# Small attention of a language-model tower: LayerNorm statistics taken one block earlier, GpSimd's order of work changed, and the softmax reciprocal split in two

### Which function is being tuned?

```python
h = tok(x)                                    # embeddings, LayerNorm
h = h + attn0(_layernorm(h))
h = h + ffn0(_layernorm(h))
h = h + state_space(_layernorm(h))
h = h + L1_ffn(_layernorm(h), ...)            # the block below

def L1_ffn(x, ...):
    h = layernorm(x, ln1_g, ln1_b)            # so two LayerNorms on the same row
    q, k, v = (split into 8 heads of 16: h @ w + b)
    scores = einsum('bqhd,bkhd->bhqk', q, k) / sqrt(16)
    attn = softmax(scores, axis=-1)
    ctx = einsum('bhqk,bkhd->bqhd', attn, v)
    x = x + ctx @ wo + bo
    h2 = layernorm(x, ln2_g, ln2_b)
    return x + moe(h2, router, w1, b1, w2, b2)
```

### Which lines change?

On GpSimd the two root chains and the row work change places within a step: the row of block j+2 comes first, then the second LayerNorm's chain and rows (now a step later, at `par == 3` and for block j-7), then the residual addition, and the first LayerNorm's chain last. VectorE takes the first LayerNorm's statistics of block j+8 where it took those of j+7, and all engines run two steps more. VectorE's reciprocal reads 8 sums and writes 8 numbers, and a copy spreads them over the 128 columns that the reciprocal wrote before. Nothing is changed in TensorE's and ScalarE's instructions within a step.

```diff
-        router_sum, router_ctx = piece(MOE_E), piece(MOE_E)
+        router_sum, router_ctx, rinv1 = piece(MOE_E), piece(MOE_E), piece(HEADS)
...
-        D_STEPS = dict(first=-7, last=nb + 5, loop_from=8, loop_to=nb - 9, unroll=4)
+        D_STEPS = dict(first=-8, last=nb + 6, loop_from=8, loop_to=nb - 9, unroll=4)
...
+                if on(j + 2):
+                    wait(pool, d_n2, j + 3, own=True)
+                    pool.tensor_tensor(scaled[:, par % 2], n2[:, par % 2], ratio[:, at(j + 2)].broadcast_to([P, P]), ALU.mult)
+                    pool.drain()
+                    pool.tensor_tensor(named[:, at(j + 2), 0:P], scaled[:, par % 2].unsqueeze(1), ctx_bias.unsqueeze(1), ALU.add).then_inc(d_based, 1)
+                if par == 3 and on(j - 4):
+                    b = at(j - 7, 4)
+                    wait(pool, d_mv3, j - 3, own=True)
+                    pool.tensor_scalar(vc, mvc[:, :, 1], LN_EPS, None, ALU.add)
+                    pool.drain()
+                    pool.tensor_tensor(rsc, vc, neg_half[:].broadcast_to([P, 4]), ALU.pow)
...
+                    pool.drain().then_inc(d_rs3, 4)
...
+                if on(j - 7):
+                    k = (par + 1) % 4
+                    row = named[:, at(j - 7), 0:P]
+                    pool.drain()
+                    pool.tensor_tensor(shifted.unsqueeze(1), row, rsc[:, k:k + 1].unsqueeze(2).broadcast_to([P, 1, P]), ALU.mult)
+                    pool.drain()
+                    pool.tensor_tensor(row, shifted.unsqueeze(1), mrp[:, k:k + 1].unsqueeze(2).broadcast_to([P, 1, P]), ALU.subtract)
+                if on(j - 3):
+                    wait(pool, d_x2, j - 2, own=True)
+                    rows = H[:, at(j - 3), :]
+                    pool.tensor_tensor(rows, rows, named[:, at(j - 3), 0:P], ALU.add).then_inc(d_hadd, 1)
                 if par == 0 and on(j + 4):
                     b = at(j + 4, 4)
                     wait(pool, d_n2, j + 4, own=True)
                     wait(pool, d_mv1, j + 8, own=True)
...
                     pool.drain().then_inc(d_rs1, 4)
                     pool.tensor_tensor(ratio[:, b], s12, va2[:, :, 1], ALU.mult)
                     pool.drain()
-                if on(j + 2):
-                    wait(pool, d_n2, j + 3, own=True)
...
-                if on(j - 3):
-                    wait(pool, d_x2, j - 2, own=True)
...
-                if par == 2 and on(j - 3):
-                    b = at(j - 6, 4)
-                    wait(pool, d_mv3, j - 2, own=True)
...
-                if on(j - 6):
-                    k = (par + 2) % 4
...
...
                 if on(j - 1):
                     wait(dve, d_exp, 2 * j)
                     wait(dve, d_t3, j + 2)
-                    dve.reciprocal(rinv2[:, (par + 1) % 2].rearrange("p (h n) -> p h n", n=DK),
-                                   rsum2[:, (par + 1) % 2].unsqueeze(2).broadcast_to([P, HEADS, DK])).then_inc(d_rinv, 1)
+                    dve.reciprocal(rinv1, rsum2[:, (par + 1) % 2])
+                    dve.drain()
+                    dve.tensor_copy(rinv2[:, (par + 1) % 2].rearrange("p (h n) -> p h n", n=DK),
+                                    rinv1.unsqueeze(2).broadcast_to([P, HEADS, DK])).then_inc(d_rinv, 1)
...
-                if on(j + 7):
-                    k = (par + 3) % 4
-                    wait(dve, d_rs1, j + 7 - k, own=True)
-                    stats(sta[:, k], mva[:, k], H[:, at(j + 7), :]).then_inc(d_mv1, 1)
+                if on(j + 8):
+                    k = par % 4
+                    wait(dve, d_rs1, j + 8 - k, own=True)
+                    stats(sta[:, k], mva[:, k], H[:, at(j + 8), :]).then_inc(d_mv1, 1)
```

More of the change, by code:

```diff
@@ L645, in attend @@
             def attend(j, par):
+                if on(j + 2):
[10 more added lines that the diff above has]
+                    pool.drain()
+                    pool.tensor_tensor(mrp, rsc, mvc[:, :, 0], ALU.mult)
+                    pool.drain()
+                    pool.drain().then_inc(d_rs3, 4)
+                    pool.tensor_copy(rstd[:, b], rsc)
+                    pool.tensor_copy(mrstd[:, b], mrp)
+                if on(j - 7):
+                    k = (par + 1) % 4
+                    row = named[:, at(j - 7), 0:P]
+                    pool.drain()
+                    pool.tensor_tensor(shifted.unsqueeze(1), row, rsc[:, k:k + 1].unsqueeze(2).broadcast_to([P, 1, P]), ALU.mult)
+                    pool.drain()
+                    pool.tensor_tensor(row, shifted.unsqueeze(1), mrp[:, k:k + 1].unsqueeze(2).broadcast_to([P, 1, P]), ALU.subtract)
[3 more added lines that the diff above has]
+                    pool.tensor_tensor(rows, rows, named[:, at(j - 3), 0:P], ALU.add).then_inc(d_hadd, 1)
                 if par == 0 and on(j + 4):
@@ L659, in attend @@
                     pool.drain()
-                if on(j + 2):
-                    wait(pool, d_n2, j + 3, own=True)
-                    pool.tensor_tensor(scaled[:, par % 2], n2[:, par % 2], ratio[:, at(j + 2)].broadcast_to([P, P]), ALU.mult)
-                    pool.drain()
-                    pool.tensor_tensor(named[:, at(j + 2), 0:P], scaled[:, par % 2].unsqueeze(1), ctx_bias.unsqueeze(1), ALU.add).then_inc(d_based, 1)
-                if on(j - 3):
-                    wait(pool, d_x2, j - 2, own=True)
-                    rows = H[:, at(j - 3), :]
-                    pool.tensor_tensor(rows, rows, named[:, at(j - 3), 0:P], ALU.add).then_inc(d_hadd, 1)
-                if par == 2 and on(j - 3):
-                    b = at(j - 6, 4)
-                    wait(pool, d_mv3, j - 2, own=True)
[L672 to L680, removed]
-                if on(j - 6):
-                    k = (par + 2) % 4
[L683 to L687, removed]
             run_steps(pool, attend, **D_STEPS)
```

### What did one profiled run look like?

One profiled execution on the slowest core, in us unless ns is written; L12 is line 12 of the kernel. 1 busy time (PEld: TensorE's weight loads), 2 busy tenths in 40 slices (PEclk: granted clock), 3 DMA queues, 4 the chain that ended last, 5 costly groups with the idle time before them and its releaser, 6 DMA issues.

```text
span 2021.6 us, 43075 instructions
## 1 busy us (share of the span) xinstructions
PE 1612.2 (80%) x10623; PEld 1330.8 (66%) x10624; DVE 1356.8 (67%) x3805; ACT 1157.7 (57%) x3810; POOL 922.9 (46%) x1645
## 2 busy tenths in 40 slices
PE   4999999999998499999999577766676673307887
PEld 2999999999997377777777545544454452206776
DVE  6888888888886767777777556676676675303443
ACT  1666666666665277777777315666666673004554
POOL 2555555555553244444444202443444442474555
PEclk8999999999999599999999787888988886558999
DMA  6000000000000900000000000000000003013330
GB/s 192 1 0 0 0 0 0 0 0 0 0 0 3 157 1 1 0 0 0 0 0 1 6 0 1 12 10 5 10 10 10 5 12 94 28 32 46 48 46 17
DMA packets 53840, 37.90 MB, mean 19 GB/s; under 512 B 10496, under 2 KB 49564, under 8 KB 53556
## 3 DMA queue, kind: packets, MB, share of 16 engines
q1 hardware_dynamic: 41508, 30.99, 6.5%
q0 software_dynamic: 12272, 6.22, 2.3%
HBM read 22.00 MB, written 17.86 MB: 20 GB/s over the span
## 4 chain that ended last, share of the span: by engine, by line
PE 48%; DVE 15%; issue 11%; ACT 9%; DVEq 8%; POOLq 4%; POOL 3%; SPq 1%; DMA 1%; ACTq 0%
PE bank L287 18%; PE bank L1553 6%; PE bank L1577 6%; PE bank L1545 6%; ACT arena L1459 5%; PE bank L1585 3%; DVE small L1262 3%; ACT bank L1399 3%; DVE parts L1153 3%; POOL sorted_x L696 2%; PE bank L1739 2%; DVEq L1322 2%; DVE arena L1282 1%; POOLq L654 1%; DVEq L1285 1%
## 5 line engine op out<-in xcount | busy, mean ns | idle before, releaser
L287 PE MATMUL bank<-parts 128*128 128x512 f32 x2304 | 597.0, 404 | 15.6 <-DVE parts L1153 3.9
L287 PEld LDWEIGHTS bank<-parts 128*128 128x128 f32 x2304 | 415.9, 189 | 141.9 <-DVE parts L1153 60.9
L621 POOL TENSOR_TENSOR parts<-arena,parts 128x512 fp32r<-128x512 f32 x128 | 164.8, 1288 | 223.6 <-ACT parts L1392 223.6
L1399 ACT ACTIVATE bank<-bank,vecT 128x512 f32<-128x512 f32 x256 | 169.6, 662 | 108.9 <-PE bank L287 106.7
L1360 ACT ACTIVATE arena<-bank,small 128x128 f32<-128x128 f32 x512 | 180.3, 378 | 81.1 <-DVE small L1072 81.1
L1459 ACT ACTIVATE arena<-bank,small 128x128 f32<-128x128 f32 x512 | 182.7, 382 | 41.8 <-DVE small L1265 41.8
L708 POOL DMA_INDIRECT out<-arena x71 | 110.3, 1554 | 83.6 <-DVE arena L1338 80.2
L1164 DVE TENSOR_TENSOR bank<-bank,arena 128x512 f32<-128x512 f32 x128 | 89.3, 698 | 83.7 <-ACT bank L1399 83.6
L1367 ACT ACTIVATE arena<-bank 128x512 f32<-128x512 f32 x128 | 76.5, 598 | 113.6 <-PE bank L287 108.7
L1730 PE MATMUL bank<-arena 128*128 128x128 f32 x128 | 34.9, 360 | 124.4 <-ACT arena L1486 124.1
L1512 ACT ACTIVATE arena<-bank,arena 128x128 f32<-128x128 f32 x284 | 81.2, 369 | 85.6 <-PE bank L1806 85.6
(11 more groups left out here) (368 smaller groups left out, 3754.1 us busy)
## 6 DMA issues: line engine op xcount, KB each, us to landing
sorted_x<-empty SPq DMA_DIRECT2D x1, 4579.5 KB, 34.7
arena<-sorted_x SPq DMA_DIRECT2D x71, 64.5 KB, 1.8
out<-big SPq DMA_DIRECT2D x16, 256.0 KB, 2.3
wide<-ids_rows SPq DMA_DIRECT2D x3, 896.0 KB, 10.7
big<-in_L_ffn_w SPq DMA_DIRECT2D x1, 2048.0 KB, 9.7
con<-in_constants SPq DMA_DIRECT2D x1, 1681.5 KB, 8.6
out<-arena POOLq DMA_INDIRECT x71
sorted_x<-wide,arena POOLq DMA_INDIRECT x64, 2.3
```

Of the source, the lines that this page charges most:

```text
L287: last = eng.matmul(dst, lhs[a], rhs[b], start=start and k == 0, stop=stop and k == 2)
L621: pool.tensor_tensor(hid_lo[:, c % 4], hid[:, (c // 2) % 2], hid_hi[:, c % 4].bitcast(F32), ALU.subtract).then_inc(lo_even, 1)
L1399: act.activation(ring[c % 4][:], ring[c % 4][:], ACT.Gelu, bias=fb1[:, c:c + 1]).then_inc(gelu_done, 1)
```

### How fast was the old version?

| what | value |
|---|---|
| median of 3 runs | 2021.58 us (2020.64 to 2026.13) |
| the profiled execution | 2023.38 us, span of its core 2021.6 us |
| mean granted TensorE clock | 0.899 |
| busy over the whole span | PE 80%, VectorE (DVE) 67%, ScalarE (ACT) 57%, GpSimd (POOL) 46% |
| steady attention, 1358 to 1474 us (116 us) | PE 77.02 us, DVE 80.40, ACT 73.36, POOL 48.78; granted clock 0.87 |

### Faster or slower?

The edit saved 1.5% of the run time.

The changed kernel takes 1991.15 us (median of 4 runs, 1989.97 to 1992.70) against 2021.53 us for the kernel before (median of 4 runs), a ratio of 0.9846 with a 95% interval of 0.9829 to 0.9863. That is 30.4 us less, where about 41 were forecast. The mean granted TensorE clock is 0.914, against 0.899.

The account below looks back on a forecast made before the run. No engine is full; small attention's ring of TensorE, VectorE and ScalarE bounds, VectorE's part without slack. Gains of about 16 us (chain) and 25 us (reciprocal), about 41, give 1981 us, 8 times in 10 between 1966 and 1996.

Parts of the forecast that it names:

- the old wait goes: Small attention, every fourth step: VectorE no longer waits for GpSimd's row behind the root chain, 54.8 us in all before L1277.
- a new wait arises: VectorE waits for GpSimd's chain before the next batch's first statistic: 2.6 us new in each of 15 batches, 39 us.
- The net gain of the old wait that goes over the new one that comes: VectorE's waits for GpSimd's root chain, 54.8 us removed against 39 us added: about 16 us gained.
- forecast: 3.1 and 0.5: VectorE's first statistic of the next batch starts 3.1 us later; idle time ahead of the reciprocal covers 0.5 of it.
- The split reciprocal: VectorE's 953 ns reciprocal becomes narrow reciprocal, drain and copy (0.17, 0.1, 0.28 us): 0.4 us saved in 64 steps, 25 us.
- The sum of 41: Whole kernel: about 16 us from the chain plus 25 us from the reciprocal, about 41 us less.
- The way to a slower kernel: New wait added while GpSimd's row still holds VectorE: 39 us on top, 25 us saved, about 2036 us; slower 0.03.

### Why was the prediction right, and which terms were mis-sized?

The main cause of the outcome: the change removes one wait of VectorE for GpSimd's root chain and creates another, shorter one. Before, once in four steps VectorE waited 3.73 us in front of the normalised rows, 54.8 us in all:

```profile
1523.36 0.34 DVE L1277 TENSOR_SCALAR arena<-big,small 128x128 f32 x1 [3.73 <-POOL wide L664]
```

Now it waits 3.01 us in front of the statistics of every fourth step, 41.9 us in all, since the statistics have room for one batch only and GpSimd runs the chain behind an addition that itself waits for VectorE. With statistics and GpSimd's order changed and the wide reciprocal kept, the kernel took 1999.46 us against 2021.62: 22.2 us of the 30.4. The split of the reciprocal (a reciprocal of 8 numbers and a copy, in place of one of 128 columns) gives the other 8.3.

The forecast said that the old wait goes, and this was right: 2.7 us were left of 54.8.

It also said that a new wait arises, because the chain must free the only buffer and stands behind GpSimd's addition, and this was right. With the chain placed ahead of GpSimd's addition and nothing else altered, the idle time ahead of the statistics fell from 49.0 to 11.3 us and the kernel took 1955.41 us, 35.7 us less than the changed one; that is the part of the possible gain that the change gives back. The forecast priced it at 39 us. With room for two batches of statistics instead, and the chain left where it was, the kernel took 1970.07 us, 21.1 us less than the changed one; so the single buffer and the chain's place both have a part in it.

The net gain of the old wait that goes over the new one that comes was forecast as 16 us, 1.05 us in each of 15 batches, and measured as 22.2. The missing term is TensorE. Between two starts of the reciprocal four steps apart lie 29.66 us before (1499.34 to 1529.00) and 28.27 us with statistics and GpSimd's order alone changed (1479.23 to 1507.50), 1.39 us less. Summed over the four steps, 3.70 us went between the reciprocal and the keys (the old wait), 2.99 us came between VectorE's addition and its statistic (the new wait), and 0.32 us of that were taken up ahead of the next reciprocal (forecast: 3.1 and 0.5). That makes 1.03 us, as forecast. The other 0.36 us lie between the start of the keys and VectorE's next addition, where the forecast saw no difference. The timeline of the kernel before, in the step after a long wait, shows TensorE's scores and VectorE's maxima, which need them:

```profile
1499.63 2.08 PE L1739 MATMUL bank<-arena 64*128 64x256 f32 x8
...
1501.74 0.69 DVE L1262 TENSOR_REDUCE small<-bank 128x4 f32<-128x512 f32 x1 [0.55 <-PE bank L1739]
```

The table of stretches of the same kernel for this place (length, then busy us of PE, PEld, DVE, ACT and POOL, granted clock, DMA share, GB/s):

```profile
1494.00:1499.00 5.00, 0.95 (x4) 0.98 (x5) 4.07 (x14) 3.47 (x19) 2.54 (x7) 0.70 0.00 0
1499.00:1502.00 3.00, 3.00 (x13) 1.93 (x12) 2.11 (x5) 1.88 (x7) 1.10 (x3) 0.50 0.00 0
```

TensorE was granted 0.50, its lower level of 1.2 GHz; in the 5 us before, it had been busy for 0.95 us. The eight score products took 2.08 us, against 1.13 us in a stretch at 2.4 GHz, and VectorE's maximum waited 0.55 us for them. In sum VectorE's idle time for the scores fell from 10.8 to 6.0 us with statistics and order alone changed, as the lines of the kernel before and of that one show:

```profile
L1262 DVE TENSOR_REDUCE small<-bank 128x4 f32<-128x512 f32 x128 | 88.2, 689 | 18.7 <-PE bank L1739 10.8 <-issue 6.6
...
L1262 DVE TENSOR_REDUCE small<-bank 128x4 f32<-128x512 f32 x128 | 88.3, 690 | 15.2 <-issue 7.9 <-PE bank L1739 6.0
```

That is 4.8 of the 6 us by which this term was too small. This idle time is 10.0 to 11.9 us in the three kernels that wait in front of the normalised rows (the one before, the one with the split alone, the one with two batches) and 6.0 to 7.4 us in the three that do not. The lower level comes there too (2.08 us for the scores at 1485.54 with the order alone), but not in every batch with a wait of 0.55 us behind it. No run changed TensorE's clock alone, so this term is read from the traces and not isolated. The Trainium skill, "TensorE: Matmul & The Clock Gate", section "Part 1: The HAM clock gate", gives the same two levels, the lower one for an idle array; the trace agrees with 0.50 granted there and 1.00 from 1506 to 1512 us.

The split reciprocal was forecast as 25 us and measured as 8.3; this is the step that failed. It subtracted durations, 953 ns less about 550, 0.4 us in each of 64 steps. The starts tell it differently. Here are two steps of the changed kernel, VectorE and GpSimd, from its timeline:

```profile
1480.87 0.20 DVE L1270 RECIPROCAL small<-small 128x8 f32<-128x8 f32 x1 [0.29 <-ACT arena L1461]
1480.92 0.40 POOL L667 TENSOR_TENSOR arena<-wide,small 128x128 f32<-128x128 f32 x1 [0.26 <-issue]
1481.14 0.26 DVE L1272 COPY arena<-small 128x128 f32<-128x128 f32 x1
1481.40 0.54 DVE L1279 TENSOR_SCALAR arena<-big,small 128x128 f32 x1
1481.46 0.40 POOL L669 TENSOR_TENSOR wide<-arena,small 128x128 f32 x1
1481.87 0.74 DVE L1284 SCALAR_TENSOR_TENSOR arena<-bank,vecT,con 128x512 f32<-128x512 f32 x1
...
1487.24 0.20 DVE L1270 RECIPROCAL small<-small 128x8 f32<-128x8 f32 x1 [0.38 <-ACT arena L1461]
1487.52 0.23 DVE L1272 COPY arena<-small 128x128 f32<-128x128 f32 x1
1487.57 1.07 POOL L656 TENSOR_TENSOR small<-small,neg_half 128x4 f32<-128x4 f32 x1 [0.15 <-issue]
1487.78 0.35 DVE L1279 TENSOR_SCALAR arena<-big,small 128x128 f32 x1
1488.04 0.75 DVE L1284 SCALAR_TENSOR_TENSOR arena<-bank,vecT,con 128x512 f32<-128x512 f32 x1
```

And one step with the wide reciprocal, of the kernel before:

```profile
1512.38 0.95 DVE L1270 RECIPROCAL arena<-small 128x128 f32<-128x128 f32 x1 [0.48 <-ACT arena L1459]
1513.26 0.25 DVE L1277 TENSOR_SCALAR arena<-big,small 128x128 f32 x1
1513.42 0.74 DVE L1282 SCALAR_TENSOR_TENSOR arena<-bank,vecT,con 128x512 f32<-128x512 f32 x1
```

From the start of the reciprocal to the start of the keys it took 1.04 us before, and takes 1.00 us in the first of these two steps and 0.80 us in the second; the two other steps of the four take 0.87 and 0.82. Three things ate the forecast of 0.4 us. The wide reciprocal let the next instruction start after 0.88 us, not after its 0.95. Behind it the normalised rows took 0.25 us and behind the short copy they take 0.35, the same as when VectorE comes to them from a long wait. And where GpSimd's work on 128 columns runs beside them they take 0.54. The three are seen in the timelines; with the split alone in the old kernel the middle duration was 346 ns too, so the second comes from the split. Between two reciprocals four steps apart the split saves 0.63 us (28.27 to 27.64, and 0.61 in the mean of ten batches), not 1.6, and 0.63 us in 16 batches are about 10, near the 8.3 measured. Where the old wait still stood, the split alone was worth only 4.1 us: in every fourth step VectorE then waited for GpSimd anyhow, and the step behind it stayed at 6.66 us, with its wait for the scores at 0.60 us.

So the direction held, and so did the mechanism of the two waits; the way in which the split was priced did not. The sum of 41 was 10.6 too large: the split was 17 too large, the moved chain 6 too small. That the two errors went opposite ways, so that the sum missed by less than the price of the split did, is luck. The way to a slower kernel, with the new wait on top of the old, did not come about, since within a step GpSimd now makes the row ahead of the chain.

### What carries over to other kernels?

When work is moved ahead to hide a chain, look for the next wait that the same semaphore ends: with a buffer for one batch, the producer of the following batch waits for the consumer of this one. Ask also what the chain stands behind in its own engine's order; here an exchange of two parts of GpSimd's step was worth 35.7 us, more than the whole change. A shortened instruction is priced by the starts of its successors in the trace, not by its duration, and only in the steps in which its engine does not wait for another afterwards.

### What did the runs show of the hardware that was not expected?

- The same VectorE instruction, 128x128 fp32 with two scalars from memory, took 248 ns (middle) behind the reciprocal of 128 columns and 346 or 347 ns behind a copy of 0.23 us, in the kernels with the split; with the wide reciprocal put back it took 248 again. Behind an idle time of 3.7 us it took 0.34 or 0.35 us in the kernel before as well. So some 0.1 us of it do not show behind the long reciprocal; why, no run shows.
- In the kernels with the split it took 0.52 to 0.55 us in nearly all steps in which a GpSimd operation on 128 columns of SBUF started within 0.07 us of it, and 0.47 us so behind the wide reciprocal; beside GpSimd's power of four numbers it stayed at 0.35. Where GpSimd's operation started 0.11 or 0.14 us after it (at 1411.74 and 1424.41 us of the kernel with two batches), it took 0.34 us, and GpSimd's operation took 0.49 and 0.45 us instead of 0.40. No run separated this by moving GpSimd's operation alone, so it is seen and not proved. The Trainium skill, "SBUF — State Buffer", section "Who interferes with whom", says that a VectorE operation in a 2-port mode and a GpSimd operation exclude each other on a shared pair of ports, the one that issues first going ahead and the other waiting. The traces agree in that one of the two grows longer, by 0.05 to 0.2 us. Which one does not always follow from the recorded starts: at 1481.40 VectorE's started 0.06 us ahead of GpSimd's and was the one that grew. No run shows in which mode VectorE's instruction ran.
- A reciprocal of 128 columns takes 953 ns and one of 8 takes 202, so 6.3 ns for each further column. VectorE's sums and products of 128 columns take 0.29 us and those of 512 take 0.69, which is 1.0 ns a column. The Trainium skill, "VectorE: DVE Perf Modes", section "First, the fixed hardware budget", says that a reciprocal divides iteratively with a repeat count of 8; the measured ratio is about 6, and no run shows whether that count sets it.
